# Masked maxima of one-expert tiles in a single VectorE operation, with a new slot table

## The edit

In the eight tiles of one expert TensorE's mask matmul is gone. VectorE adds a mask row to the scores and takes the maximum in one operation, `tensor_tensor_reduce`, which also writes the masked scores to a bf16 buffer that nobody reads. The mask is one 128 by 512 bf16 buffer, made once by GpSimd; a narrower tile reads its right end. Ahead of each such operation VectorE executes one increment of a semaphore that nobody waits for (`held`). The tiles of two and four experts stay as they were. The slots of nearly all pieces of work on all engines are new, among them the order of the tiles. The row of idle increments on VectorE ahead of the loop grows from 34 to 108 and moves into the first phase, in which only the first batch is prepared, behind the slot (1, 15).

```diff
@@ -39,7 +39,7 @@
 FGW = 96
 TAIL_LAG = 3
 LOOK = 2
-FETCH_PAD = 34
+FETCH_PAD, PAD_AT = 108, (1, 15)
 X2_RING, MIX_RING = 8, 4
 
 
@@ -47,51 +47,51 @@
 MX_BANKS = 3
 
 MAX_TILES = [
-    (2, 3, 1), (2, 2, 1), (3, 0, 1), (0, 0, 4), (2, 0, 1), (3, 3, 1), (1, 0, 2), (3, 1, 1), (1, 2, 2), (2, 1, 1),
-    (3, 2, 1),
+    (2, 0, 1), (1, 0, 2), (3, 2, 1), (3, 1, 1), (2, 1, 1), (1, 2, 2), (3, 3, 1), (0, 0, 4), (3, 0, 1), (2, 3, 1),
+    (2, 2, 1),
 ]
-MAX_SLOT = [0, 2, 4, 4, 5, 8, 10, 10, 10, 14, 15]
+MAX_SLOT = [1, 1, 1, 4, 4, 7, 8, 12, 12, 12, 14]
 TILES = len(MAX_TILES)
 
 CHUNKS = [(0, e, 1) for e in range(4)] + [(1, e, 1) for e in range(4)] + [(2, 0, 2), (2, 2, 2), (3, 0, 4)]
-CHUNK_SLOT = [0, 0, 2, 2, 5, 5, 7, 9, 11, 14, 15]
+CHUNK_SLOT = [1, 1, 2, 2, 4, 4, 5, 6, 12, 13, 14]
 PT_OFF = [0, 2048, 3584, 4608]
 PT_W = 5120
 LAST_CHUNK = [3, 7, 9, 10]
 
-AV_SLOT = [6, 13, 15, 15]
+AV_SLOT = [10, 15, 15, 16]
 
 
 REST = (2, 3)
-ADD_SLOT, ADD_PARTS = 9, 2
+ADD_SLOT, ADD_PARTS = 11, 2
 
 
 USES = [
-    ("mT", 0, 0, 1), ("q", 0, 1, 0), ("nat0", 0, 2, 1), ("nat1", 0, 4, 1), ("L", 0, 6, 0), ("LT", 0, 8, 1),
-    ("xnT", 0, 10, 1), ("hu0", 0, 14, 0), ("hu1", 0, 14, 1), ("q", 1, 1, 0), ("msg0", 1, 2, 1), ("msg1", 1, 3, 0),
-    ("nat0", 1, 3, 1), ("nat1", 1, 4, 1), ("mT", 1, 5, 0), ("L", 1, 6, 1), ("fxT", 1, 8, 1), ("LT", 1, 9, 0),
-    ("h1T", 1, 11, 1), ("fxT_b", 1, 12, 1), ("h1T_b", 1, 12, 0), ("h2", 2, 1, 0), ("xn2T", 2, 1, 1), ("mT", 2, 2, 1),
-    ("sxT", 2, 3, 0), ("h2_b", 2, 6, 1), ("q", 2, 6, 0), ("L", 2, 7, 1), ("LT", 2, 8, 1), ("nat0", 2, 9, 0),
-    ("kT", 2, 10, 1), ("nat1", 2, 12, 0), ("mT", 3, 4, 1), ("q", 3, 4, 0), ("nat0", 3, 7, 1), ("nat1", 3, 8, 0),
-    ("L", 3, 9, 1), ("foT", 3, 9, 0), ("foT_b", 3, 9, 1), ("fg", 3, 10, 0), ("v", 3, 10, 0), ("LT", 3, 11, 1),
-    ("fg_b", 3, 12, 0), ("sxn", 3, 13, 0),
+    ("nat0", 0, 2, 1), ("mT", 0, 3, 0), ("nat1", 0, 4, 1), ("q", 0, 6, 0), ("L", 0, 7, 1), ("LT", 0, 11, 0),
+    ("xnT", 0, 11, 1), ("hu0", 0, 13, 0), ("hu1", 0, 14, 1), ("L", 1, 0, 0), ("q", 1, 1, 0), ("msg0", 1, 2, 1),
+    ("msg1", 1, 2, 0), ("nat0", 1, 3, 1), ("fxT", 1, 4, 1), ("nat1", 1, 4, 0), ("mT", 1, 5, 0), ("h1T", 1, 5, 1),
+    ("LT", 1, 7, 0), ("fxT_b", 1, 10, 1), ("h1T_b", 1, 14, 0), ("xn2T", 2, 0, 1), ("h2", 2, 1, 0), ("sxT", 2, 3, 1),
+    ("q", 2, 4, 0), ("h2_b", 2, 5, 1), ("L", 2, 5, 1), ("mT", 2, 10, 0), ("LT", 2, 10, 1), ("nat0", 2, 12, 0),
+    ("nat1", 2, 12, 1), ("kT", 2, 13, 0), ("L", 3, 0, 1), ("mT", 3, 2, 1), ("q", 3, 5, 0), ("foT", 3, 5, 1),
+    ("foT_b", 3, 7, 0), ("fg", 3, 9, 1), ("LT", 3, 10, 1), ("v", 3, 11, 0), ("nat0", 3, 12, 1), ("sxn", 3, 13, 1),
+    ("fg_b", 3, 14, 1), ("nat1", 3, 14, 1),
 ]
 
 PLACE_AT = (0, 3)
-V_SLOT, OM_SLOT = 3, 0
+V_SLOT, OM_SLOT = 7, 0
 
 VECTOR_AT = {
-    "stats": (0, 0), "upd0": (0, 12), "upd1": (0, 14), "agg0": (1, 2), "agg1": (1, 2), "x2": (1, 3),
-    "stats2": (1, 6), "nz": (3, 9), "gate": (2, 10), "gate2": (3, 3), "y": (0, 6), "xc": (0, 9), "var": (0, 10),
-    "xs": (1, 2), "nzf": (1, 12), "y2": (2, 1), "mean2": (2, 2), "xc2": (2, 3), "var2": (2, 3), "xs2": (2, 10),
-    "head": (3, 9), "head2": (3, 9), "out": (3, 15),
+    "stats": (0, 3), "upd0": (0, 14), "upd1": (0, 14), "agg0": (1, 2), "agg1": (1, 3), "x2": (1, 4),
+    "stats2": (1, 6), "nz": (2, 15), "gate": (2, 14), "gate2": (3, 2), "y": (0, 5), "xc": (0, 11), "var": (0, 15),
+    "xs": (1, 1), "nzf": (1, 8), "y2": (2, 1), "mean2": (2, 4), "xc2": (2, 4), "var2": (2, 9), "xs2": (2, 15),
+    "head": (3, 7), "head2": (3, 10), "out": (3, 13),
 }
 SCALAR_AT = {
-    "xn": (0, 5), "xn2": (1, 10), "adj": (0, 13), "lex": (3, 0), "sq": (0, 13), "sq2": (2, 5), "fex": (3, 9),
+    "xn": (0, 9), "xn2": (1, 12), "adj": (0, 10), "lex": (3, 3), "sq": (0, 12), "sq2": (2, 6), "fex": (3, 9),
 }
 POOL_AT = {
-    "rs": (0, 0), "rs2": (1, 2), "mix0": (3, 4), "mix1": (3, 4), "mix2": (3, 7), "mix3": (3, 15), "trs": (0, 5),
-    "g": (0, 13), "fx": (1, 1), "h1m": (2, 4), "trs2": (2, 7), "g2": (3, 1), "fo": (3, 2), "fmul": (3, 14),
+    "rs": (0, 2), "rs2": (1, 5), "mix0": (3, 5), "mix1": (3, 7), "mix2": (3, 15), "mix3": (3, 15), "trs": (0, 13),
+    "g": (0, 13), "fx": (1, 3), "h1m": (2, 2), "trs2": (2, 13), "g2": (2, 14), "fo": (3, 3), "fmul": (3, 8),
 }
 BANK = {(name, k): bank for name, k, _, bank in USES}
 
@@ -278,6 +278,8 @@
         identb = sb("identb", [P, P], BF16)
         maskneg = sb("maskneg", [P, NE, P], BF16)
         masknegT = sb("masknegT", [P, NE, P], BF16)
+        maskrow = sb("maskrow", [P, S], BF16)
+        masked = sb("masked", [P, MX_BANKS, S], BF16)
         blocks = sb("blocks", [P, NH])
         picks = sb("picks", [P, C, D])
         warm = sb("warm", [P, 1])
@@ -600,6 +602,7 @@
             for t in (ident, identb, maskneg):
                 pool.memset(t[:], 0.0)
             pool.memset(masknegT[:], 0.0)
+            pool.memset(maskrow[:], 0.0)
             pool.memset(blocks[:], 1.0)
             pool.memset(nat_w[:, :, 0:P], 0.0)
             pool.memset(fgT_s[:], 0.0)
@@ -616,6 +619,8 @@
             for n in range(NH):
                 pool.affine_select(out=nat_w[:, n, 0:P], in_=nat_w[:, n, 0:P], compare_op=ALU.not_equal, fill=1.0, base=0,
                                    pattern=[[-1, P]], channel_multiplier=1)
+            pool.affine_select(out=maskrow[:], in_=maskrow[:], compare_op=ALU.is_ge, fill=BIG, base=S - P,
+                               pattern=[[-1, S]], channel_multiplier=1)
             pool.affine_select(out=masknegT[:], in_=masknegT[:], compare_op=ALU.is_ge, fill=BIG, base=0,
                                pattern=[[0, NE], [1, P]], channel_multiplier=-1)
 
@@ -696,9 +701,11 @@
                     c, e0, ne = MAX_TILES[pos]
                     w = P * (c + 1)
                     for i in range(ne):
-                        nc.tensor.matmul(MX[:, mx_bank(n, pos), i * w:i * w + w], QT[0:96, n, e0 + i, P * c:P * c + P],
-                                         KT[0:96, n, 0:w], start=(i == 0), stop=False)
-
+                        mm = nc.tensor.matmul(MX[:, mx_bank(n, pos), i * w:i * w + w], QT[0:96, n, e0 + i, P * c:P * c + P],
+                                              KT[0:96, n, 0:w], start=(i == 0), stop=(ne == 1))
+                    if ne == 1:
+                        mm.then_inc(mx_full, 1)
+                        return
                     diag = MX[:, mx_bank(n, pos), 0:ne * w].rearrange("p (e s) -> p e s", e=ne)[:, :, P * c:w]
                     nc.tensor.matmul(diag, identb[:], maskneg[:, 0:ne, :], start=False, stop=True).then_inc(mx_full, 1)
 
@@ -1022,9 +1029,6 @@
         def _(dve):
             nc.vector.memset(KT[96:98], -MSCALE).then_inc(k_rows, 1)
 
-            for _ in range(FETCH_PAD):
-                held(dve)
-
             def place():
 
                 dve.wait_ge(w_in, 16 * N_W)
@@ -1060,6 +1064,12 @@
                         wait(dve, mhi_done, b * 4 + n - 1)
                     c, e0, ne = MAX_TILES[pos]
                     w = P * (c + 1)
+                    if ne == 1:
+                        held(dve)
+                        nc.vector.tensor_tensor_reduce(out=masked[:, mx_bank(n, pos), 0:w], in0=MX[:, mx_bank(n, pos), 0:w], in1=maskrow[:, S - w:S],
+                                                       scale=1.0, scalar=BIG, op0=ALU.add, op1=ALU.max,
+                                                       accum_out=mx[:, n % 2, e0, c:c + 1]).then_inc(mx_free, 1)
+                        return
                     tile = MX[:, mx_bank(n, pos), 0:ne * w].rearrange("p (e t) -> p e t", e=ne)
                     nc.vector.tensor_reduce(mx[:, n % 2, e0:e0 + ne, c], tile, AX.X, ALU.max).then_inc(mx_free, 1)
 
@@ -1293,6 +1303,9 @@
                             prep(v + 1, at)
                         if ph is PHASES[0] and at == PLACE_AT:
                             place()
+                        if ph is PHASES[0] and at == PAD_AT:
+                            for _ in range(FETCH_PAD):
+                                held(dve)
                         if ph.prev:
                             mix(v - 1, at)
                         for t, b in tails(ph, v, tail_a, tail_b):
```

## The program it belongs to

```python
q = jnp.einsum('bnsd,neod->bneso', sx, wq)
k = jnp.einsum('bnsd,nod->bnso', sx, wk)
v = jnp.einsum('bnsd,nod->bnso', sx, wv)
causal = jnp.where(jnp.tril(jnp.ones((s, s), bool)), 0.0, -jnp.inf).astype(x.dtype)
scores = jnp.einsum('bnesd,bntd->bnest', q, k) * d ** 0.5 + causal
att = jax.nn.softmax(scores, axis=-1)
qkv = jnp.einsum('bnest,bntd->bnesd', att, v)
```

## Where the time went without the edit

| | before |
|---|---|
| time of the profiled execution | 1209.97 us |
| its span | 1208.1 us |
| PE (TensorE) busy | 1091.7 us, 90% |
| DVE (VectorE) busy | 878.3 us, 73% |
| ACT (ScalarE) busy | 660.3 us, 55% |
| POOL (GpSimd) busy | 615.9 us, 51% |
| share of the chain that ended last | PE 57%, DVE 9%, issue 7%, ACT 5%, POOL 4% |
| idle time of DVE before its row maxima | 89.3 us, of it 75.6 us ended by a mask matmul |

### Its profile

How to read it: one execution, slowest core, us unless ns; L and a number is a source line. 1 busy time by engine, 2 the same in 40 slices (tenths; PEclk the granted TensorE clock), 3 DMA queues, 4 the chain that set the end, 5 groups by cost and what they waited for, 6 DMA issues and landing times.

```text
span 1208.1 us, 33303 instructions
## 1 busy us (share of the span) xinstructions
PE 1091.7 (90%) x10836; PEld 664.5 (55%) x10928; DVE 878.3 (73%) x2013; ACT 660.3 (55%) x1458; POOL 615.9 (51%) x545
## 2 busy tenths in 40 slices
PE   3689999999999999999999999999999999998632
PEld 3346656565656556565656556565656556554312
DVE  3366666777877878777877878777877878776565
ACT  2236565565656665665665665565666665555310
POOL 2012251557555556657465656657465556656412
PEclk9689999999999999999999999999999999999855
DMA  3243434242342423241342424342243422320000
GB/s 109 79 121 77 118 82 116 80 109 62 90 119 77 116 75 108 82 119 52 83 121 82 116 69 112 84 114 58 80 120 86 112 73 70 87 78 19 1 18 17
DMA packets 81898, 102.43 MB, mean 85 GB/s; under 512 B 11700, under 2 KB 61364, under 8 KB 81844
## 3 DMA queue, kind: packets, MB, share of 16 engines
q1 hardware_dynamic: 81844, 101.72, 30.4%
HBM read 63.41 MB, written 23.07 MB: 72 GB/s over the span
## 4 chain that ended last, share of the span: by engine, by line
PE 57%; DVE 9%; issue 7%; ACT 5%; POOL 4%; DVEq 1%; POOLq 0%; ACTq 0%
PE O L729 9%; PE ST L714 8%; PE MX L699 8%; PE SH L784 7%; PE SH L765 4%; PE SH L812 4%; PE SH L757 3%; PE MX L703 3%; PE SH L736 2%; PE ST L717 2%; ACT PT L909 2%; PE SH L855 1%; PE SH L850 1%; DVE mx L1064 1%; PE SH L866 1%
## 5 line engine op out<-in xcount | busy, mean ns | idle before, releaser
L1064 DVE TENSOR_REDUCE mx<-MX 128x1 f32<-128x384 f32 (+3 forms) x704 | 422.7, 635 | 89.3 <-PE MX L703 75.6
L909 ACT ACTIVATE PT<-ST 128x512 f32<-128x512 f32 (+1 forms) x704 | 371.5, 560 | 116.5 <-PE ST L717 113.0
L568 POOL TENSOR_TENSOR psum<-PT 128x768 f32<-128x768 f32 x128 | 233.3, 1845 | 60.4 <-ACT PT L909 49.4
L699 PE MATMUL MX<-KT,QT 96*128 96x128 f16 (+3 forms) x1024 | 239.9, 302 | 12.6 <-DVE mx L1064 7.5
L714 PE MATMUL ST<-QT,KT 98*128 98x512 f16 (+1 forms) x704 | 239.2, 365 | 8.7 <-ACT PT L909 5.2
L632 POOL TENSOR_TENSOR trs<-tvs,mhalf 128x16 f32<-128x16 f32 x30 | 87.7, 2924 | 270.1 <-DVE tvs L1208 270.1
L729 PE MATMUL O<-PT,V 128*32 128x512 f32 (+3 forms) x2048 | 182.8, 445 | 3.4 <-ACT PT L909 3.1
L703 PE MATMUL MX<-maskneg,identb 128*128 128x128 bf16 (+2 forms) x676 | 162.0, 240 | 0.0
L717 PE MATMUL ST<-masknegT,identb 128*128 128x128 bf16 (+1 forms) x640 | 148.1, 231 | 0.0
L714 PEld LDWEIGHTS ST<-QT,KT 98*128 98x128 f16 x704 | 69.3, 98 | 132.7 <-ACT PT L909 57.9
L699 PEld LDWEIGHTS MX<-KT,QT 96*128 96x128 f16 x1024 | 89.0, 98 | 81.0 <-DVE mx L1064 21.5
(11 more groups left out here) (180 smaller groups left out, 1638.8 us busy)
## 6 DMA issues: line engine op xcount, KB each, us to landing
QT<-q_scratch SPq DMA_DIRECT2D x128, 256.0 KB, 4.0
adj_i<-adj SPq DMA_DIRECT2D x16, 1024.0 KB, 7.6
q_scratch<-qhi SPq DMA_DIRECT2D x64, 128.0 KB
q_scratch<-qlo SPq DMA_DIRECT2D x64, 128.0 KB
mrep<-nonzero_scratch SPq DMA_DIRECT2D x64, 128.0 KB
xin<-x SPq DMA_DIRECT2D x16, 256.0 KB, 4.3
x2ring<-x SPq DMA_DIRECT2D x16, 256.0 KB, 4.3
KT<-khi SPq DMA_DIRECT2D x128, 32.0 KB, 3.2
```

The source lines that it names most:

```text
L568: pool.tensor_tensor(psum[:, e0:e0 + ne], first, second, ALU.add).then_inc(added, 1)
L699: nc.tensor.matmul(MX[:, mx_bank(n, pos), i * w:i * w + w], QT[0:96, n, e0 + i, P * c:P * c + P], KT[0:96, n, 0:w], start=(i == 0), stop=F ...
L909: nc.scalar.activation(PT[:, n % 2, a:a + ne * w], ST[:, (11 * n + c) % 2, 0:ne * w], ACT.Exp, scale=SCALE).then_inc(exp_done, 1)
L1064: nc.vector.tensor_reduce(mx[:, n % 2, e0:e0 + ne, c], tile, AX.X, ALU.max).then_inc(mx_free, 1)
```

## Expected

PE, busy 97% of the steady loop, was taken as most often setting the pace, DVE close behind. 27 us less, 14 us given back and 2 us for increments made about 11 us less: 1198 us, range 1170 to 1222 us.

## On the chip

Change in run time: -1.6%.

The kernel after takes 1188.88 us (median of four runs, 1187.35 to 1191.83), against 1208.98 us for the kernel before on the same chip: a ratio of 0.984, 95% interval 0.982 to 0.986, or 20.1 us less. The forecast was 1198 us, in a range of 1170 to 1222 us.

The account below looks back on a forecast made before the run.

Parts of the forecast that it names:

- 27 us of TensorE's stream, nearly all on the engine that bounds the loop: Steady loop, PE: removing 512 mask matmuls, 0.05 to 0.055 us of stream each, saves 26 to 28 us.
- 38 to 56 us more on VectorE, of which 12 to 16 us show: Steady loop, DVE: 0.07 to 0.11 us more for each of 512 maxima, mostly in idle time; 12 to 16 us on the path.
- 690 to 730 ns estimated: DVE's masked maximum of 512 columns, set against 686 ns for the old reduction and 680 ns for the nearest two-source operation.
- 0.07 us for each of the 512: DVE's queue: the idle increment ahead of each masked maximum takes about 0.07 us.
- the 14 us forecast: Part of PE's saving given back on the path, where PE waits for a bank of MX or SH.
- 0 to 4 us for the idle increments: First phase: 108 increments of about 0.07 us, beside the second layer norm's chain through other engines; 2 us in the sum.
- The new slots can move it by some 15 us either way: Schedule of nearly all work: some 15 us faster or slower, expected to suit the new load.
- an operation that was to bring 13 us: The fused mask and maximum: 27 us less on PE, 14 us given back through DVE.
- The other side: DVE paces, masked maxima take 750 ns or more, PE waits at each head: about 1225 us; slower by over 0.5%: 0.25.

## Afterwards

### Why the prediction got the range and missed the reasons

**The main cause.** The kernel became 20.1 us faster, and most of that is the new slots. With the mask matmul and the plain reduction put back, and slots and idle increments left new, the kernel took 1193.3 us: 15.5 us less than before. The new operation takes off another 4.4 us. With the old slots and the new row of idle increments the same operation made the kernel 7.3 us slower (1216.1 us). The gain and the operation can't be taken apart further than this: the operation is worth having only with slots chosen for it. That the slots and not the increments made the 15.5 us was not run by itself, but the kernel before shows no wait without a releaser on DVE and 21 packets in the instruction queue, so there were no such stops for the increments to mend.

**"27 us of TensorE's stream, nearly all on the engine that bounds the loop."** This step failed. The step in the stream, 0.055 us for a mask matmul, is right: without the 512 matmuls PE is busy 27.5 us less in the new slots. But it wasn't on the path in full. With the mask matmuls left out and nothing in their place the kernel took 7.9 us less with the old slots (1200.9 us), and 8.8 us less with the new ones (1184.5 against 1193.3 us), a third of the 27 us or less. PE was busy 97% of the loop, and the chain of the kernel before lay on it for 57%; with the matmuls gone from the old slots it is 27%, with 20% on GpSimd and 14% on DVE. This suggests that a chain through the other engines was almost as long as PE's work; no run shows that chain by itself.

**Where the rest went.** One part is found, for the new slots. In the kernel after a mean of 16 elements on DVE takes 1.74 us beside an addition on GpSimd, and PE waits 1.6 us behind it in each iteration, 19.2 us in 12 waits. With the mask matmuls put back the additions start behind the mean, which takes 0.17 us, and PE waits only 1.5 us for it in all: the saved matmuls brought this wait about. With the mean moved one slot later the kernel took 1179.9 us, 9.0 us less. Some 10 us of the 27.5 us are left. Which link holds them, what took the saving in the old slots, where the mean is never longer than 0.18 us, and which change in the slots brings the 15.5 us, stays open.

**"38 to 56 us more on VectorE, of which 12 to 16 us show."** The first number was two to three times too large. It counts operations and increments, so DVE's busy time, in which no increment is counted, can't be held against it (and the busy time after also holds some 20 us of the long mean). Against the same slots with the plain reduction and no mask, the fused form with its increments makes DVE 3.8 us busier and adds 14.5 us of idle time ahead of the maxima: some 18 us. The masked maximum takes 679 ns, instead of the 690 to 730 ns estimated. The accumulator read of 82 ns, on which the prediction did not reckon at all, runs beside the next operation, and back to back the new form repeats every 0.60 us, like the old. So where maxima follow back to back the increment is hidden too, and 0.07 us for each of the 512 was the term that was too large. (0.07 us times 512 is 36 us, not 38.) The share on the path was 4.4 us with the new slots (1188.9 against 1184.5 us without any mask), a third of the 14 us forecast, and 15.1 us with the old ones (1216.1 against 1200.9 us). The direction was right, and the size belongs to the schedule.

**"0 to 4 us for the idle increments."** The cost is in that range as far as the start shows it: ahead of the loop the larger row makes the mixture's first operation 2.1 us later with the new slots (151.1 and 153.2 us), and not at all with the old ones. But the step missed what the increments are for. With the old row of 34 and all else new the kernel took 1212.6 us, 23.7 us more, and the whole gain was gone: DVE stood up to 2.9 us at one place in the iterations of the loop, waiting for no engine, and 74 packets went over the instruction queue instead of 25. With the old slots the same swap was worth 39.6 us (1255.6 against 1216.1 us). The Trainium skill, Runtime: NRT & Kernel Launch, section Instruction fetch mechanics, states that instructions come in pages, and that a taken branch to a page outside the current two has to wait for its fetch. The extra packets and the stop in every iteration agree with it; that the stop is such a fetch is not shown beyond that.

**"The new slots can move it by some 15 us either way."** The sum without this term gives 1199 us and the forecast was 1198 us, so it was counted at about 1 us, and it held the main cause: 15.5 us with the old operation, 16.4 us without any mask (1200.9 to 1184.5 us), 27.2 us with the new operation (1216.1 to 1188.9 us). That the time of 1198 us came within 10 us of 1188.9 us was luck: an operation that was to bring 13 us, and brought 4.4 us in these slots, stood in for a part of the slots' 15.5 us.

**The other side.** The way to about 1225 us, with DVE setting the pace, masked maxima of 750 ns or more and TensorE waiting for banks, came up in part with the new operation and the old slots: 1216.1 us, and TensorE's matmuls waited 11.4 us instead of 2.1 us for two operations of DVE that free banks, though the masked maxima of 512 columns took only 687 ns.

### What to carry to other kernels

Work taken from an engine that is busy 97% of the time is worth its stream time only while no chain through the other engines is as long; run the kernel with that work left out before sizing the rest (here 8 to 9 us of 27). Treat a schedule that is chosen anew as a term of its own: try the old operation in the new slots and the new operation in the old slots. When an unrolled loop grows, look for a wait without a releaser that comes at the same instruction in each iteration, and at the packets of the instruction queue, before judging the new operation.

### What the hardware showed that was not expected

- The number and place of idle increments ahead of VectorE's loop are worth 24 us (1188.9 to 1212.6 us) and 40 us (1216.1 to 1255.6 us), with the same operations in the loop: stops of about 3 us in each iteration, and 74 packets instead of 25.
- A reduction fused with an addition, 128 by 512 from PSUM with a bf16 mask row, takes 679 ns, and its accumulator read of 82 ns starts together with the next operation where maxima follow back to back.
- An operation of DVE on 16 elements, started beside GpSimd's addition on 768 columns, lasts until that addition ends: 1.74 us, and 1.14 us where it started later into it, instead of 0.17 us.
